# An mLSTM block and two local-attention layers on eight cores: products of ones at the start, split weight loads, layer norm scale and bias moved, raw weights in other tiles

**Profile.** One profiled execution on the slowest core, in us unless ns is written; L12 is line 12 of the kernel. 1 busy time (PEld: TensorE's weight loads), 2 busy tenths in 40 slices (PEclk: granted clock), 3 DMA queues, 4 the chain that ended last, 5 costly groups with the idle time before them and its releaser, 6 DMA issues.

```text
span 291.8 us, 6761 instructions; the slowest of 8 cores (288.6 to 291.8 us)
## 1 busy us (share of the span) xinstructions
PE 251.4 (86%) x2476; PEld 186.0 (64%) x2480; DVE 216.3 (74%) x498; ACT 189.0 (65%) x573; POOL 151.8 (52%) x176
## 2 busy tenths in 40 slices
PE   0797999988999949987879999979999898996991
PEld 0475668666856416466766886658657767796791
DVE  2858659889889988999877655988588376644665
ACT  1174595512492456897966989578989997882240
POOL 7448031301154485689765823758876768632212
PEclk9997999999999999999999999999999999998897
DMA  6980000000000002010000110200130000020101
GB/s 105 333 277 37 0 1 2 2 0 3 2 0 18 3 1 65 19 38 0 2 20 1 30 29 0 54 2 0 28 70 0 11 0 11 3 53 3 28 1 54
DMA packets 9859, 9.55 MB, mean 33 GB/s; under 512 B 5729, under 2 KB 7777, under 8 KB 9698
## 3 DMA queue, kind: packets, MB, share of 16 engines
q1 hardware_dynamic: 9538, 8.57, 11.7%
q10 hardware_dynamic: 288, 0.56, 0.5%
HBM read 5.45 MB, written 0.52 MB: 20 GB/s over the span
## 4 chain that ended last, share of the span: by engine, by line
DVE 36%; PE 26%; issue 9%; ACT 9%; DMA 8%; SPq 6%; POOL 5%; DVEq 1%; POOLq 0%; ACTq 0%
DVE prod L1223 8%; PE bank L557 5%; DMA work<-rotary_in 4%; ACT work L992 4%; DVE stats L1071 3%; DMA stream<-stream 3%; SPq L722 3%; PE bank L463 3%; DVE qT L1195 2%; DVE nrm L1084 2%; PE bank L622 2%; DVE nbias L1236 2%; PE bank L623 2%; PE bank L492 2%; PE bank L634 2%
## 5 line engine op out<-in xcount | busy, mean ns | idle before, releaser
L835 POOL TENSOR_TENSOR rotr<-prod 128x512 f32<-128x512 f32 x32 | 41.0, 1280 | 21.6 <-DVEq L1230 13.7
L557 PE MATMUL bank<-wqkv_sb,sT 128*128 128x512 f32 x96 | 46.3, 606 | 4.7 <-DVEq L1229 3.5
L992 ACT ACTIVATE work<-bank,nbias 128x128 f32<-128x128 f32 x128 | 45.2, 393 | 4.9 <-DVE nbias L1236 4.9
L1223 DVE TENSOR_TENSOR prod<-bank,rot 128x1024 f32<-128x1024 f32 x32 | 39.0, 1220 | 6.6 <-ACT sqr L964 3.2
L850 POOL TENSOR_TENSOR work<-work,rden 128x512 f32<-128x512 f32 x32 | 33.0, 1054 | 16.3 <-DVE rden L1249 16.1
L811 POOL TENSOR_SCALAR veps<-mv 128x2 f32<-128x2 f32 x28 | 6.1, 218 | 61.7 <-DVEq L1078 61.4
L842 POOL TENSOR_TENSOR rotr<-rotr,rs 128x1024 f32<-128x1024 f32 x16 | 30.4, 1901 | 4.5 <-ACT rs L975 2.9
L557 PEld LDWEIGHTS bank<-wqkv_sb,sT 128*128 128x128 f32 x96 | 16.5, 190 | 22.6 <-issue 10.9
L992 ACT ACTIVATION_READ_ACCUMULATOR work<-bank,nbias 128x1 f32 x128 | 29.9, 233 | 0.0
L1236 DVE TENSOR_REDUCE nbias<-bank 128x4 f32<-128x512 f32 x32 | 20.6, 678 | 6.5 <-PE bank L588 5.9
L812 POOL TENSOR_TENSOR rstd<-veps,minus_half 128x2 f32<-128x2 f32 x28 | 19.9, 712 | 2.3
(11 more groups left out here) (141 smaller groups left out, 626.7 us busy)
## 6 DMA issues: line engine op xcount, KB each, us to landing
work<-v SPq DMA_DIRECT2D x16, 128.0 KB, 2.3
wqkv_sb<-wqkv_in SPq DMA_DIRECT2D x1, 1536.0 KB, 12.3
stream<-stream SPq DMA_DIRECT2D x16, 56.0 KB, 2.1
work<-w_in SPq DMA_DIRECT2D x1, 682.0 KB, 8.2
x_in<-x SPq DMA_DIRECT2D x4, 128.0 KB, 8.9
mw<-mlstm_w_in ACTq DMA_DIRECT2D x1, 512.0 KB, 8.7
mw<-mlstm_w_in SPq DMA_DIRECT2D x1, 512.0 KB, 8.1
wo_sb<-wo_in SPq DMA_DIRECT2D x1, 512.0 KB, 11.0
```

What stands on the lines that cost most here:

```text
L557: T.matmul(use.tile[:, :], sT[b][:, t * P:(t + 1) * P], wqkv_sb[:, l - 1, w * HD:(w + 1) * HD], start=True, stop=True))
L835: link(g.tensor_tensor(added, straight_on, crossed[:, :, ::-1, :], ALU.add))
L992: ins = A.activation(probs[b][t][:, h, :], use.tile[:, j * P:(j + 1) * P], ACT.Exp, bias=nbias[b][:, t, h:h + 1], accum_out=rsum[b][:, t, ...
L1223: V.tensor_tensor(prod[w][:, :, :, :], src, tab, ALU.mult).then_inc(v_step.sem, 1)
```

**Starting point.**

| | before |
|---|---|
| runs, us | 296.48, 296.87, 294.11 |
| median, us | 296.48 |
| profiled execution: time, us | 294.68 |
| profiled execution: span of the slowest core, us | 291.8 |
| spans of the 8 cores, us | 288.6 to 291.8 |
| TensorE products, busy us (share) | 251.4 (86%) |
| VectorE | 216.3 (74%) |
| ScalarE | 189.0 (65%) |
| GpSimd | 151.8 (52%) |
| HBM read, MB | 5.45 |

**Computes.**

```python
x = x + ln(mlstm(ln(x)))          # 8 heads of 64, 256 steps
x = x + ln(ffn(ln(x)))

# mlstm: gates, decayed outer products (the kernel uses the equivalent masked products)
q, k, v = h @ Wq.T, h @ Wk.T / 8, h @ Wv.T
i, f, o = exp(h @ Wi.T + bi), exp(h @ Wf.T + bf), sigmoid(h @ Wo.T + bo)
C = f * C + i * outer(v, k);  n = f * n + i * k
out = (C @ q) / max(abs(sum(n * q)), 1) * o
out = (ln(out) * ln_g + ln_b) @ W_out.T

# ffn: two layers
for l in range(2):
    q, k, v = split(shift_token(x) @ wqkv[l])
    q, k = rotary_xpos(l2norm(q) * q_scale[l], l2norm(k) * k_scale[l])
    x = x + local_attention(q, k, v, window=64) @ wo[l]
    a, g = split((ln(shift_token(x)) * ln_g[l] + ln_b[l]) @ w1[l] + b1[l])   # 341 each
    x = x + (a * gelu(g)) @ w2[l] + b2[l]
```

**Change tried.**

- VectorE writes the tile of ones first, and TensorE makes 50 products of it with itself (128x128, bf16) before anything else.
- The mLSTM weights come in four loads with a semaphore each, two on each queue.
- `w1` is loaded straight into place; the layer norm's scale and bias are applied by ScalarE in the copy of the turned rows ahead of the MLP; `b1` is used from `cols`. The 24 products, the scaling of `w1` and VectorE's adds go.
- Raw `w_out`, the spread bias, the rotary tables and the bias rows lie in `prod` and `sqr`, which the attention layers use later.
- `picks` builds a [128, 8] tile and spreads it by one copy.
- All of `SLOTS` and `BANKS` is another order. Of the four columns, one for each engine (TensorE, ScalarE, VectorE, GpSimd), the first stages are shown.

```diff
     "setup": {
         "picks": (None, None, None, (  0,), None),
-        "masks": (None, None, None, (  2,), None),
-        "scale_weights": (None, (  4,), None, (  3,), None),
-        "scale_tables": (None, None, None, (  6,), None),
-        "split_biases": (None, None, (  2,), None, None),
-        "fold_biases": ((  8,), None, ( 11,), None, None),
+        "masks": (None, None, None, (  1,), None),
+        "scale_weights": (None, None, None, (  6,), None),
+        "scale_tables": (None, None, None, (  7,), None),
+        "split_biases": (None, None, (  1,), None, None),
+        "fold_biases": (( 13,), None, ( 15,), None, None),
     MLSTM: {
-        "x_stats": (None, None, (  0,   6,   7,   4), (  1,   5,   7,   4), None),
-        "x_norm": (None, None, (  1,   9,  12,   8), None, None),
-        "x_turn": ((  0,  11,  35,  12), (  0,   8,  19,   7), None, None, None),
-        "gates": ((  1,  15,  37,  14), (  3,  10,  22,  14), (  3,  15,  29,  18), None, None),
-        "heads_q": ((  2,  17,  60,  38), (  1,  11,  30,  21), None, None, None),
-        "heads_k": ((  5,  23,  61,  34), None, ( 10,  20,  49,  28), None, None),
-        "heads_v": ((  3,  24,  63,  21), (  2,  15,  32,  16), None, None, None),
+        "x_stats": (None, None, (  0,   4,   3,   6), (  2,   4,   3,   5), None),
+        "x_norm": (None, None, (  2,   7,   5,  10), None, None),
+        "x_turn": ((  0,   2,  26,  10), (  0,   1,  14,  11), None, None, None),
+        "gates": ((  3,   4,  39,  20), (  3,   5,  23,  16), (  9,  13,  33,  21), None, None),
+        "heads_q": (( 14,  25,  67,  32), (  7,  13,  36,  17), None, None, None),
+        "heads_k": ((  1,   7,  66,  41), None, (  8,  12,  51,  31), None, None),
+        "heads_v": (( 11,   5,  61,  49), (  9,   2,  30,  24), None, None, None),
...
# TensorE
                 def mlp_up(b, l, k):
-                    once.wait(w1_ready, 1)
+                    once.wait(layer_loaded, 16 * 4)
                 def fold_biases(b, l):
...
-                    o = claim("b1")
-                    for l1 in range(DEPTH):
-                        for w in range(2):
-                            for k, (a, m) in enumerate(HB):
-                                c = (l1 * 2 + w) * 3 + k
-                                last = T.matmul(o.tile[0:m, c:c + 1], w1_raw[:, l1, w * HID + a:w * HID + a + m],
-                                                cols[:, LB + l1:LB + l1 + 1], start=True, stop=True)
-                    full(o, to_dve, last)
+                pe.wait_ge(ones_ready, 1)
+                for _ in range(50):
+                    T.matmul(banks[int(BANKS[0][0])].tile[:, 0:P], ones_bf[:, :], ones_bf[:, :], start=True, stop=True)
# loads: SyncE's queue, then ScalarE's
                 load_x(0)
-                sp.dma_start(mw[:, 0:2, :], mlstm_w[:, 0:2, :]).then_inc(qk_loaded, 16)
+                sp.dma_start(mw[:, 0, :], mlstm_w[:, 0, :]).then_inc(q_loaded, 16)
+                sp.dma_start(mw[:, 2, :], mlstm_w[:, 2, :]).then_inc(v_loaded, 16)
                 load_x(1)
-                sp.dma_start(bias_n, bias_rows).then_inc(bias_loaded, 16)
                 load_x(2)
                 load_x(3)
                 sp.dma_start(w_out_raw, w_out_in).then_inc(raw_loaded, 16)
-                sp.dma_start(w1_raw, w1).then_inc(raw_loaded, 16)
-                sp.dma_start(lent[:, tables_at:raw_end], rotary).then_inc(raw_loaded, 16)
+                sp.dma_start(raw_rotary, rotary).then_inc(raw_loaded, 16)
                 sp.dma_start(wqkv_sb[:, :, :], wqkv).then_inc(layer_loaded, 16)
                 sp.dma_start(wo_sb[:, :, :, :], wo).then_inc(layer_loaded, 16)
+                sp.dma_start(w1_sb[:, :, :], w1).then_inc(layer_loaded, 16)
...
-                act.dma_start(mw[:, 2:4, :], mlstm_w[:, 2:4, :]).then_inc(vo_loaded, 16)
+                act.dma_start(mw[:, 1, :], mlstm_w[:, 1, :]).then_inc(k_loaded, 16)
+                act.dma_start(bias_n, bias_rows).then_inc(bias_loaded, 16)
+                act.dma_start(mw[:, 3, :], mlstm_w[:, 3, :]).then_inc(o_loaded, 16)
# GpSimd
                 def picks(b, l):
-                    link(g.memset(pick[:, :, :], 0.0))
+                    link(g.memset(head_of[:, :], 0.0))
                     for part in range(3):
-                        ins = g.affine_select(out=pick[:, :, :], in_=pick[:, :, :], compare_op=ALU.not_equal, fill=1.0,
-                                              base=-32 * part, pattern=[[-1, H], [0, P]], channel_multiplier=1)
...
+                        link(g.affine_select(out=head_of[:, :], in_=head_of[:, :], compare_op=ALU.not_equal, fill=1.0,
+                                             base=-32 * part, pattern=[[-1, H]], channel_multiplier=1))
+                    g.tensor_copy(pick[:, :, :], head_of[:, :].unsqueeze(2).broadcast_to([P, H, P])).then_inc(picks_ready, 1)
                 def scale_weights(b, l):
-                    pool.wait_ge(raw_loaded, 16 * 3)
+                    pool.wait_ge(raw_loaded, 16 * 2)
# ScalarE
+                def affine_T(b, l):
+                    use = made[b, l, "nT"][-1]
+                    once.wait(gates_loaded, 16)
+                    A.activation(nT[b][:, :], wait_full(use)[:, 0:SEQ], ACT.Identity, scale=cols[:, LG + l - 1:LG + l],
+                                 bias=cols[:, LB + l - 1:LB + l]).then_inc(use.free, 1)
...
-                def scale_w1(b, l):
...
-                    for l1 in range(DEPTH):
-                        ins = A.activation(w1_sb[:, l1, :], w1_raw[:, l1, :], ACT.Copy, scale=cols[:, LG + l1:LG + l1 + 1])
...
-                    "mlp_in": normal_T,
+                    "mlp_in": affine_T,
# VectorE
                 def zeros_and_ones():
+                    V.memset(ones_bf[:, :], 1.0).then_inc(ones_ready, 1)
...
-                    V.memset(ones_bf[:, :], 1.0)
```

More of the change, by code:

```diff
@@ L56 @@
-        "gate_bias": ((  4,  18,  46,  22), None, (  5,  17,  34,  19), None, None),
-        "heads_k": ((  5,  23,  61,  34), None, ( 10,  20,  49,  28), None, None),
-        "heads_v": ((  3,  24,  63,  21), (  2,  15,  32,  16), None, None, None),
-        "heads_o": (( 36,  16,  62,  49), ( 20,   9,  31,  25), None, None, None),
[9 rows of a table removed]
-        "outputs_norm": (None, None, ( 37,  30,  79,  46), None, None),
-        "outputs0": (( 51,  42, 105,  64), ( 26,  23,  72,  33), None, None, None),
-        "outputs1": (( 54,  43, 106,  65), ( 27,  24,  73,  34), None, None, None),
@@ L72 @@
-        "mlstm_project": (( 57,  50, 109,  66), None, ( 47,  41,  87,  51), ( 20,  16,  46,  23), None),
-        "mlstm_residual": (None, None, ( 50,  45,  91,  56), ( 22,  18,  48,  24), None),
-        "mlstm_out": (None, None, ( 52,  48,  94,  63), None, (  1,   0,  10,   3)),
-    },
-    1: {
-        "layer_in": (( 75,  69, 119,  89), ( 39,  35,  88,  52), None, None, None),
[22 rows of a table removed]
[L100 to L103, removed]
[3 rows of a table removed]
-        "mlp_down": ((148, 138, 193, 170), None, (126, 117, 166, 145), None, ( 15,  14,  25,  20)),
-    },
@@ L109 @@
-    2: {
-        "layer_in": ((154, 144, 198, 175), (126, 114, 174, 147), None, None, None),
[22 rows of a table removed]
-        "residual": ((219, 202, 228, 221), None, (190, 181, 202, 192), None, ( 29,  26,  31,  30)),
-        "shifted": (None, None, (196, 184, 205, 198), ( 97,  94, 100,  98), None),
-        "shifted_norm": (None, None, (199, 186, 207, 200), None, None),
-        "mlp_in": ((230, 217, 237, 231), (210, 198, 214, 209), None, None, None),
[3 rows of a table removed]
-        "mlp_down": ((243, 229, 244, 240), None, (220, 203, 222, 215), None, None),
-        "final_stats": (None, None, (221, 204, 223, 216), (102,  99, 103, 101), None),
-        "final": (None, None, (224, 206, 225, 219), None, ( 33,  32,  35,  34)),
+        "x_stats": (None, None, (  0,   4,   3,   6), (  2,   4,   3,   5), None),
@@ new lines @@
+        "x_norm": (None, None, (  2,   7,   5,  10), None, None),
+        "x_turn": ((  0,   2,  26,  10), (  0,   1,  14,  11), None, None, None),
+        "gates": ((  3,   4,  39,  20), (  3,   5,  23,  16), (  9,  13,  33,  21), None, None),
+        "heads_q": (( 14,  25,  67,  32), (  7,  13,  36,  17), None, None, None),
+        "gate_bias": ((  6,  12,  52,  31), None, ( 11,  14,  38,  24), None, None),
+        "heads_k": ((  1,   7,  66,  41), None, (  8,  12,  51,  31), None, None),
@@ new lines @@
+        "heads_v": (( 11,   5,  61,  49), (  9,   2,  30,  24), None, None, None),
+        "heads_o": (( 16,  15,  68,  42), ( 10,   8,  37,  20), None, None, None),
[9 rows of a table added]
+        "outputs_norm": (None, None, ( 36,  32,  74,  60), None, None),
+        "outputs0": (( 50,  43,  96,  84), ( 25,  21,  61,  50), None, None, None),
+        "outputs1": (( 51,  44,  97,  85), ( 26,  22,  62,  51), None, None, None),
```

(131 more changed lines are left out.)

**Forecast.** TensorE was taken to set the pace, fed late and slow in the first 40 us. Savings there of 7.8 us, less 1 us for masks, let 6 to 7 us reach the end: 289.5 us, range 284 to 296.

**After the run.** New time over old: 1.030, so slower.

The changed kernel took 304.24 us (median) beside 295.67 us for the kernel before: 1.030 times as long, 95% interval 1.024 to 1.037. The profiled execution took 303.94 us, with spans of 294.7 to 302.1 us on the eight cores. TensorE was busy for 258.7 us (before 251.4), VectorE for 217.6 (216.3), ScalarE for 191.4 (189.0), GpSimd for 148.7 (151.8). 5.4 us of TensorE's are the products of ones. So hardly any work was added, and the loss is idle time and clock.

What follows compares the result with a forecast made beforehand.

Steps and rivals of the forecast that it cites:

- The new order and banks of everything later I cannot price.: Stages behind the start, all engines: left without a price; 6 to 7 us of saving were let arrive at the end.
- strongest case for a slower kernel: Attention layers: VectorE or bank evacuations come late, the saved start turns into waits and a longer tail, 300 us; slower 0.11.
- Time given back at the start should largely reach the end.: TensorE, nearly always busy after the first 40 us: time saved there largely reaches the end if VectorE keeps up.
- The products of ones were to make the first real products quick.: First eight products of L451: 3.78 us against 1.99 later; filling TensorE's idle stretch saves the 1.8 us lost.
- GpSimd's wait for the raw weights and the products for `b1` would go.: GpSimd's 7.27 us at L795 and TensorE's L652 products: 2.45 us of work and roughly 1.84 us idle saved.
- The clock of 0.66 from 25 to 30 us "should not recur".: TensorE's granted clock behind a thin stretch costs 1.7 us; with denser work most of it should not recur.
- The copy with scale and bias and the four loads at nothing.: Layer norm's scale and bias ride in a copy made anyway, priced at nothing; the four weight loads likewise.

**Why the prediction was wrong.**

The main cause is the new order of the stages, with its banks. With the old order and banks, and without the products of ones, everything else of the change kept, the kernel took 298.07 us, 1.003 [0.999, 1.008] of the kernel before. With the new order, also without the products, it took 301.97 us, 1.023 [1.018, 1.029]. The whole change measured 1.030 [1.024, 1.037], and 1.027 [1.023, 1.031] when it was timed again; whether the products of ones carry the small rest stays open. No run put the order and the banks back one at a time. The forecast was 289.5 us, in a range of 284 to 296.

- **"The new order and banks of everything later I cannot price."** This is the step that failed: a term that could not be priced was put into the sum as zero, and 0.11 was left for a slower kernel. The order was most of the diff's lines, and it is the one term that is shown to move the time. From 60 to 140 us TensorE got 60.9 us of work done (busy time times granted clock) where it had got 70.3. Of these 9.4 us, 4.1 are idle time, mostly waits for VectorE (11.6 us in all, 8.7 before), and 5.3 are low clock behind such holes. VectorE is busy for some 87 to 90% of that stretch in both kernels. That the order is what loses there holds without the products of ones too: as means of the eight cores 61.4 us with the new order, 70.1 with the old. The forecast's strongest case for a slower kernel, 300 us, was such waits; it had no place for the clock that falls behind them. Which of the order's exchanges matter stays open: no run put the old order into that stretch alone, and moving one norm ahead of its neighbour there only split a hole of 4.25 us into 1.66 and 2.67.
- **"Time given back at the start should largely reach the end."** It did not. With the old order and the rest of the change, without the products of ones, the first turn was 2.2 us earlier, the first mLSTM scores 1.1, the last mLSTM projection 0.4, and the end no earlier. On the slowest core the gain was gone by the first scores (25.08 us, 25.09 in the kernel before), because the splitting of the bias rows on VectorE was a second chain of the same length. In the new order the first scores came 10.4 us later than before (34.7 against 24.3), yet the first projection 0.6 us sooner. A late start is not free in that order, though: two runs that moved the splitting further back had the scores 2.9 and 5.2 us later still and ended later than the changed kernel. By 60 us the new order had VectorE 2.8 us of work behind the old (41.6 us busy against 44.4, both without the products of ones); how much of the loss behind 60 us comes from that, no run shows.
- **The products of ones were to make the first real products quick.** They ended at 6.5 us, the first real product came at 13.50 after 7.0 us of rest, and eight products took 3.78 us, no better than before. The step overlooked a line of the diff: the splitting of the bias rows moved from behind the first layer norm to ahead of it on VectorE, with a wait for its load. With the splitting moved back behind the first gates, TensorE still rested 2.4 to 3.7 us, and the eight took 3.08 to 3.78 us. Where the first turn followed within 1.1 us (old order, products kept) the same eight took 1.99 us on seven of eight cores and 3.40 on the other, so the mechanism mostly holds, but only when the real work follows at once. The Trainium skill, "TensorE: Matmul & The Clock Gate", Part 1, says that the slow state is the default and activity releases it; the 3.78 us behind a rest and the 1.99 us without one agree.
- **GpSimd's wait for the raw weights and the products for `b1` would go.** Both went: the 7.27 us on GpSimd to nothing, the 2.45 us of products altogether. The load that GpSimd stood for did lie on the chain that ended last in the kernel before (12.41 us of it). Yet with it shortened in the old order, so that GpSimd's copy came 3.9 us earlier, and with the 24 products gone, the time stayed at 1.003: the splitting of the bias rows held the start in its place.
- **The clock of 0.66 from 25 to 30 us "should not recur".** There it did not: the clock was 1.00 from 20 to 40 us. It fell elsewhere: to 0.51 from 10 to 20 us, 0.74 from 100 to 110, 0.70 from 130 to 140, each behind a hole in TensorE's work; at 131.46 us the same sixteen products took 3.76 us that took 1.95 at 116.95.
- **The copy with scale and bias and the four loads at nothing.** Together with the shorter picks, the missing products for `b1` and the other tiles the sum is nothing, 1.003 [0.999, 1.008]; its terms were not measured one by one. The copy is not quite free: each took 0.56 us on ScalarE where it had taken 0.38, 1.5 us over the eight.

**What to carry to other kernels.**

When a diff reorders every stage of a kernel whose engines wait for each other all the time, that order is the change: price it first, or widen the range to what it can do, and read the order of each engine for a wait that has moved ahead of the first useful operation. Before a saving at the start is carried to the end, look for the next chain behind the one that it shortens: here it was as long, and 2.2 us at the first turn were nothing at the end. Price a hole in TensorE's work with the clock behind it: here the clock took more than the idle time did. Exchanging two neighbours in a busy engine's order can move a hole and not close it.

**What the runs showed of the hardware that was not expected.**

The norm of two 128x512 tiles on VectorE took 3.27 us at 126.24 us, while GpSimd worked on the rotated product and then its scaling, and 3.27 us on all eight cores; with the norm ahead of that product, and so ahead of this GpSimd work, the same two operations took 1.00 us:

```profile
126.24 3.27 DVE L1077 TENSOR_SCALAR qT<-qT,mv,rstd 128x512 f32<-128x512 f32 x2
127.33 1.90 POOL L835 TENSOR_TENSOR rotr<-rotr,rs 128x1024 f32<-128x1024 f32 x1 [0.20 <-ACT rs L975]
```

```profile
126.16 1.00 DVE L1077 TENSOR_SCALAR qT<-qT,mv,rstd 128x512 f32<-128x512 f32 x2 [2.17 <-POOL rstd L805]
```

The Trainium skill, "SBUF — State Buffer", section "SBUF: two separate sides", says that VectorE in some modes and GpSimd lock one pair of ports against each other for a whole instruction; the 3.27 and 1.00 us agree. The 2.3 us gained by it did not reach the end.
